# A two-layer local-attention network with a gated side branch: the w2 matmuls spread anew, both w1 remainders in one matmul group, and the prologue's loads in a new order

### What is the reference?

```python
xn = layernorm(x)
s = attn(xn)                     # banded attention (span 256, no softmax), then layernorm
h = xn
for l in range(2):               # two layers
    q, k, v = split(shift(h) @ wqkv[l], 3)         # 8 heads of 64; windows of 512
    q, k = rotary(l2norm(q) * qs, l2norm(k) * ks)
    h = h + local_attention(q, k, v) @ wo[l]       # a window sees itself and the one before
    a, g = split(layernorm(shift(h)) @ w1[l] + b1[l], 2)   # 2 x 2730 columns
    h = h + (a * gelu(g)) @ w2[l] + b2[l]
out = x + s * silu(h)
```

### Which lines change?

The 42 live columns of a in pair 21 move to columns 64 to 105 of the first half of that pair's w1 tile, behind the 42 of g, so that pair 21 is one group of 8 matmuls. The gelu then reads partitions 0 to 63 and writes 64 to 127, and the multiply works on 64 to 127; w2's last 42 rows move to match, and the lower half of ffn's last slice is zeroed once. fill_edges takes two w2 matmuls out of each score chunk with a PV group (18 of 80 per step); the four later places get 14, 16, 4 and 80 instead of 6, 16, 8 and 66. The squares for the statistics have four buffers instead of two. Of the w2 results that are added during the LayerNorm, the first three go between its slices. In the prologue the x tiles of window 1 are loaded before the first window is spilled; GpSimd waits for two of them before it casts wo, and casts the first four w1 tiles and wqks only at slot 12, when all four are there.

```diff
+LAST = (PAIRS - 1) * 128
+    w1p[:, :, 0, LAST + 64:HID + 64] = w1[:, :, LAST:HID]
+    w1p[:, :, 1, LAST:] = 0.0
...
-    w2p[:, 0:HID] = w2
+    w2p[:, 0:LAST] = w2[:, 0:LAST]
+    w2p[:, LAST + 64:HID + 64] = w2[:, LAST:]
...
+LATE_AT = (1, 2, 4)
...
 def fill_edges(n):
-    per = [80 // (4 * nch(n))] * (4 * nch(n)) if 0 <= n < NSTEP else []
-    rest = [6, 16, 8, 66] if per else [176]
+    per = []
+    if 0 <= n < NSTEP:
+        for j in range(4 * nch(n)):
+            p, ci = divmod(j, nch(n))
+            full = 20 // nch(n)
+            per.append(full - 2 if p and ci in pv_slot(n) else full)
+    rest = [14, 16, 4, 80] if per else [176]
...
-    ysq = [at(f"ysq{i}", [128, 512], BF16, R1 + 10240 + 1024 * i) for i in range(2)]
+    ysq = [at(f"ysq{i}", [128, 512], BF16, R1 + (10240, 11264, 4096, 5120)[i]) for i in range(4)]
...  sp_prog
         sp_tab(sp, 0)
-        sp_spill(sp, 0)
         for s in range(-1, NSTEP):
...
                     sp_x(sp, m, 0)
                     sp_x(sp, m, 1)
+                if s < 0:
+                    sp_spill(sp, 0)
...  pool_prog
-        pool_wo(pl, 0)
-        for r in range(3):
-            pl.dma_start(out=dr["wqks"][0, r], in_=dr["wqkv"][0, r]).then_inc(d_cq, 16)
-        for k in range(4):
-            pool_w1(pl, k)
...
+        for i in range(2):
+            pl.wait_ge(d_xr[i], 16)
+        pool_wo(pl, 0)
...
+                if n == 0 and k == 12:
+                    for i in range(2):
+                        pl.wait_ge(d_xr[i], 32)
+                    for kk in range(4):
+                        pool_w1(pl, kk)
+                    for r in range(3):
+                        pl.dma_start(out=dr["wqks"][0, r], in_=dr["wqkv"][0, r]).then_inc(d_cq, 16)
...  pe_pair
+            if k == PAIRS - 1:
+                mm.then_inc(pe_w1, 2)
+                break
             mm.then_inc(pe_w1, 1)
...  act_pair
+        else:
+            act.activation(out=gel[k % 2][64:128, :], in_=PS[0:64, 2 * (k % 2), :], func=AF.Gelu,
+                           bias=b1_c(s // NW, 0, k)[0:64, :]).then_inc(a_ge, 1)
...  dve_slot
+            else:
+                if s == 0:
+                    dve.memset(ffn[0:64, k, :], 0.0)
+                dve.scalar_tensor_tensor(out=ffn[64:128, k, :], in0=PS[64:128, 2 * (k % 2), :],
+                                         scalar=b1_c(s // NW, 1, k)[64:128, :],
+                                         in1=gel[k % 2][64:128, :],
+                                         op0=ALU.add, op1=ALU.mult).then_inc(v_ff, 1)
...  dve_prog
             for i in range(5):
-                if i == 1 and late:
-                    dve_yc(dve, s, late[0])
-                if i == 4 and late:
-                    dve_yc(dve, s, late[1])
+                if i in LATE_AT and late:
+                    dve_yc(dve, s, late[LATE_AT.index(i)])
                 dve_lnk(dve, n, i)
```

More of the change, by code:

```diff
@@ L98, in _pack_params @@
     b1p[:, 1, 0:HID] = b1[:, 0:HID]
+    b1p[:, 0, LAST + 64:HID + 64] = b1[:, HID + LAST:]
+    b1p[:, 1, LAST + 64:HID + 64] = b1[:, LAST:HID]
     b1c = b1p.reshape(2, 2, PAIRS, 128).transpose(3, 0, 1, 2).reshape(128, 2 * 2 * PAIRS)
@@ L782, in pe_stats @@
             pe.wait_ge(a_ysq, n * 8 + kc + 1)
-            pe.matmul(out=PS[:, 5, :], lhsT=ones_m[:], rhs=ysq[kc % 2][:],
+            pe.matmul(out=PS[:, 5, :], lhsT=ones_m[:], rhs=ysq[kc % 4][:],
                       start=(kc == 0), stop=(kc == NKC - 1)).then_inc(pe_st, 1)
@@ L982, in act_pair @@
             act.wait_ge(v_ff, K - 1)
-        act.activation(out=gel[k % 2][:], in_=PS[:, 2 * (k % 2), :], func=AF.Gelu,
-                       bias=b1_c(s // NW, 0, k)).then_inc(a_ge, 1)
+        if k < PAIRS - 1:
+            act.activation(out=gel[k % 2][:], in_=PS[:, 2 * (k % 2), :], func=AF.Gelu,
+                           bias=b1_c(s // NW, 0, k)).then_inc(a_ge, 1)
+        else:
+            act.activation(out=gel[k % 2][64:128, :], in_=PS[0:64, 2 * (k % 2), :], func=AF.Gelu,
+                           bias=b1_c(s // NW, 0, k)[0:64, :]).then_inc(a_ge, 1)
     def act_chunk(act, n, j):
@@ L1016, in act_ln @@
             act.wait_ge(v_y, n * 8 + kc + 1)
-            if kc >= 2:
-                act.wait_ge(pe_st, n * 8 + kc - 1)
-            act.activation(out=ysq[kc % 2][:], in_=hv(kc, w, 0, 512), func=AF.Square
+            if kc >= 4:
+                act.wait_ge(pe_st, n * 8 + kc - 3)
+            act.activation(out=ysq[kc % 4][:], in_=hv(kc, w, 0, 512), func=AF.Square
                            ).then_inc(a_ysq, 1)
@@ L1185, in dve_slot @@
                 dve.wait_ge(pe_w2, s * 8)
-            dve.scalar_tensor_tensor(out=ffn[:, k, :], in0=PS[:, 2 * (k % 2) + 1, :],
-                                     scalar=b1_c(s // NW, 1, k), in1=gel[k % 2][:],
-                                     op0=ALU.add, op1=ALU.mult).then_inc(v_ff, 1)
+            if k < PAIRS - 1:
+                dve.scalar_tensor_tensor(out=ffn[:, k, :], in0=PS[:, 2 * (k % 2) + 1, :],
+                                         scalar=b1_c(s // NW, 1, k), in1=gel[k % 2][:],
+                                         op0=ALU.add, op1=ALU.mult).then_inc(v_ff, 1)
[5 more added lines that the diff above has]
+                                         in1=gel[k % 2][64:128, :],
+                                         op0=ALU.add, op1=ALU.mult).then_inc(v_ff, 1)
         if n >= NSTEP:
@@ L1374, in dve_prog @@
             for i in range(5):
-                if i == 1 and late:
-                    dve_yc(dve, s, late[0])
-                if i == 4 and late:
-                    dve_yc(dve, s, late[1])
+                if i in LATE_AT and late:
+                    dve_yc(dve, s, late[LATE_AT.index(i)])
                 dve_lnk(dve, n, i)
-            for c in late[2:]:
+            for c in late[len(LATE_AT):]:
                 dve_yc(dve, s, c)
```

### What does the profiler show before the change?

How to read it: one execution, slowest core, us unless ns; L and a number is a source line. 1 busy time by engine, 2 the same in 40 slices (tenths; PEclk the granted TensorE clock), 3 DMA queues, 4 the chain that set the end, 5 groups by cost and what they waited for, 6 DMA issues and landing times.

```text
span 3592.9 us, 48079 instructions; the slowest of 8 cores (3579.0 to 3592.9 us)
## 1 busy us (share of the span) xinstructions
PE 3168.5 (88%) x15754; PEld 1405.4 (39%) x15754; DVE 1550.6 (43%) x2334; ACT 1524.1 (42%) x2163; POOL 591.5 (16%) x649
## 2 busy tenths in 40 slices
PE   1477889898998989999999999999999997999996
PEld 0133333333343433434344444444444443444443
DVE  1453444444353534343434343535353432136557
ACT  1443435344444434443444434343434342145656
POOL 2140211203040302121203030303030301000000
PEclk7589999999999999999999999999999999999997
DMA  9159663646455563634333333333333325313222
GB/s 163 53 138 201 171 168 120 159 152 139 151 147 141 154 155 105 177 111 144 120 123 118 117 121 114 124 113 128 126 116 134 107 102 188 129 48 106 94 83 100
DMA packets 109808, 463.60 MB, mean 129 GB/s; under 512 B 12320, under 2 KB 20640, under 8 KB 100768
## 3 DMA queue, kind: packets, MB, share of 16 engines
q1 hardware_dynamic: 102480, 407.62, 33.2%
q0 software_dynamic: 7088, 52.90, 10.1%
HBM read 470.43 MB, written 72.35 MB: 151 GB/s over the span
## 4 chain that ended last, share of the span: by engine, by line
PE 67%; DVE 9%; DMA 8%; ACT 7%; issue 7%; another core or an unknown queue 1%; POOL 0%; DVEq 0%; ACTq 0%; SPq 0%; POOLq 0%
PE ps L654 30%; PE ps L676 8%; PE ps L759 7%; PE ps L862 6%; DMA w1sl<-w1s 5%; PE ps L739 4%; PE ps L772 3%; DVE efd L1273 3%; PE ps L865 2%; PE ps L720 2%; DVE o_asm L1254 2%; ACT pT L998 1%; PE ps L883 1%; PE ps L897 1%
## 5 line engine op out<-in xcount | busy, mean ns | idle before, releaser
L654 PE MATMUL ps<-h2n,w1sl 128*128 128x512 bf16 x5632 | 1298.4, 385 | 136.4 <-DMA w1sl<-w1s 78.9
L654 PEld LDWEIGHTS ps<-h2n,w1sl 128*128 128x128 bf16 x5632 | 548.4, 99 | 787.3 <-issue 184.9
L759 PE MATMUL ps<-ffn,w2sl 128*128 128x512 bf16 x2816 | 670.7, 381 | 14.6 <-DMA w2sl<-w 11.2
L1186 DVE SCALAR_TENSOR_TENSOR ffn<-ps,c_cols,gel 128x512 bf16<-128x512 f32 x352 | 264.1, 750 | 774.9 <-PE ps L654 584.5
L983 ACT ACTIVATE gel<-ps,c_cols 128x512 bf16<-128x512 f32 x352 | 242.1, 688 | 556.3 <-PE ps L654 555.3
L759 PEld LDWEIGHTS ps<-ffn,w2sl 128*128 128x128 bf16 x2816 | 261.5, 98 | 332.4 <-issue 63.0
L998 ACT ACTIVATE pT<-ps,negm 128x1024 bf16<-128x1024 f32 (+3 forms) x312 | 325.7, 1079 | 133.9 <-PE ps L720 133.5
L629 POOL TENSOR_TENSOR efp<-yh,rs 128x512 f32<-128x512 bf16 x48 | 75.8, 1579 | 1602.2 <-DVE nb L1370 1602.2
L575 POOL TENSOR_TENSOR t<-qc,tab 128x512 f32<-128x512 bf16 x128 | 162.8, 1272 | 654.6 <-ACT qc L924 426.8
L1244 DVE TENSOR_TENSOR pT<-pT,c_mask_pf 128x512 bf16<-128x512 bf16 (+1 forms) x312 | 113.3, 363 | 290.8 <-ACT pT L998 289.6
L862 PE MATMUL ps<-xnT,W 128*128 128x512 bf16 x1024 | 230.8, 379 | 1.2 <-DVE yh L1262 1.2
(11 more groups left out here) (134 smaller groups left out, 3052.9 us busy)
## 6 DMA issues: line engine op xcount, KB each, us to landing
w1sl<-w1s SPq DMA_DIRECT2D x330, 512.0 KB, 3.6
w2sl<-w2s SPq DMA_DIRECT2D x120, 704.0 KB, 4.4
W<-wqks SPq DMA_DIRECT2D x45, 1024.0 KB, 8.7
x<-x SPq DMA_DIRECT2D x32, 512.0 KB, 3.6
out<-x SPq DMA_DIRECT2D x32, 512.0 KB, 2.6
xr<-x SPq DMA_DIRECT2D x28, 512.0 KB, 6.1
w1sl<-w POOLq DMA_DIRECT2D x22, 512.0 KB, 9.6
w1s<-w1sl SPq DMA_DIRECT2D x22, 512.0 KB, 8.4
```

The lines of the kernel that those rows point to most:

```text
L654: mm = pe.matmul(out=PS[:, 2 * (k % 2) + ga, :], lhsT=w1sl[K % 4][:, kc, ga * 128:(ga + 1) * 128], rhs=h2n[:, kc, :], start=(j == 0), stop ...
L759: mm = pe.matmul(out=PS[:, c % 2, :], lhsT=w2sl[C % 2][:, fk, :], rhs=ffn[:, fk, :], start=(fk == 0), stop=(fk == PAIRS - 1))
L1186: dve.scalar_tensor_tensor(out=ffn[:, k, :], in0=PS[:, 2 * (k % 2) + 1, :], scalar=b1_c(s // NW, 1, k), in1=gel[k % 2][:], op0=ALU.add, op ...
```

### How fast was the old version?

| what | value |
|---|---|
| times of three runs | 3598.13, 4019.76, 4047.1 us (median 4019.76) |
| profiled execution: time; span of its slowest core | 3594.53 us; 3592.9 us |
| spans of the 8 cores; granted TensorE clock | 3579.0 to 3592.9 us; 0.955 to 0.959 |
| busy: TensorE, VectorE, ScalarE, GpSimd | 88%, 43%, 42%, 16% |
| TensorE busy in the first eight fortieths of the span (tenths) | 1 4 7 7 8 8 9 9 |
| transfer engines busy in the same (tenths) | 9 1 5 9 6 6 3 6 |
| chain of work that ended last | PE 67%, DVE 9%, DMA 8%, ACT 7%, issue 7% |

### What was expected?

The prediction took TensorE, busy for 88% of the span, to bound the kernel. Its terms, 45 + 27 + 30 = 102 us off 3598.13 us, gave 3496 us, 2.8% less; range 3455 to 3540 us.

### What happened to the run time?

The edit saved 3.9% of the run time.

| | before | changed |
|---|---|---|
| times | 3598.13, 3595.93 us | 3458.53, 3455.75, 3454.83, 3456.91 us |
| median of them | 3597.0 us | 3456.3 us |
| profiled execution: time; span | 3594.53 us; 3592.9 us | 3458.53 us; 3456.9 us |
| busy: TensorE, VectorE, ScalarE, GpSimd | 88%, 43%, 42%, 16% | 90%, 45%, 44%, 17% |

The ratio is 0.9609, 95% interval 0.9586 to 0.9632: 141 us less. The forecast was 3496 us, 102 us less.

What follows compares the result with a forecast made beforehand.

Steps and rivals of the forecast that it cites:

- The prologue: Before the first matmul on xnb: x tiles loaded ahead of the casts remove about 45 us of TensorE's 55.1 us stop.
- The packing: Last pair of 16 steps: 8 of 16 matmuls go, 128 in all, 29.5 us by the rows, 27 us taken.
- The steps' waits: In the steps, the new spread of w2 matmuls shortens TensorE's waits by 30 us together.
- Cover for the LayerNorm: Behind the statistics: 14 more w2 matmuls per step take 30 us off the h2n waits of 42.8 us.
- Cover ahead of the last PV group: Ahead of the last PV group: eight more matmuls shorten the o_asm waits by 10 us.
- emptier chunks waiting for the exponentials: Score chunks: eighteen fewer matmuls bring TensorE nearer to ScalarE's exponentials, whose 15.6 us of waits may grow by 10 us.
- The strongest way to a slower kernel: Step 0 and chunks: late casts return 45 us, bare chunks cost 64 us, giving 3635 us; chance of slower 0.03.

### Why was the prediction right in direction and 39 us short?

The change made the kernel 141 us faster (ratio 0.9609, interval 0.9586 to 0.9632); 102 us were forecast, 3496 against 3456.3 us, which is at the very edge of the stated range (3455 to 3540 us). **The main cause is the new dealing of the w2 matmuls together with the four buffers for the squares: put back together as before, with packing and prologue kept, the kernel took 85 us more (3541 us).** With the prologue's old order put back alone it took 37 us more (3493.5 us), with the last pair in two groups again 27 us more (3481 and 3485 us).

- *The prologue, forecast 45 us: the mechanism right, 8 us too high.* TensorE's wait for the normalised x tile of the next window went from 55.1 to 11.2 us. The forecast took the 12.5 us from the landing of the x tile to the matmul as all that stays; its own rows then give 55.1 - 12.5 = 42.6 us and not 45. That the wait left is near 12.5 us is luck: the tile now lands at 29.0 us and its matmul starts 31.4 us later. The first QKV matmul starts at 38.7 instead of 34.4 us (34.1 us with the old order put back), as the last of the QKV weights lands later, and from there to the matmul on xnb it takes 21.7 us, since ScalarE takes up the tile's statistics only at 45.05 us, behind its work on the first QKV units. The postponed casts cost step 0 little: 195.8 us, against 193.3 us with the old order (medians of the cores). The Trainium skill, "DMA: Bandwidth & Descriptors", section "Issuing engines are not separate DMA queues", says that transfers started by different engines run on the same 16 engines and interleave; the trace agrees: the first x tile, started by SyncE, landed 55.1 us after its issue behind all the casts that GpSimd had started, and 25.1 us after it beside the three QKV casts. The tiles were also issued 28.5 us earlier, and no run parts the two causes.

- *The packing, forecast 27 us: right.* 27 us measured, for 128 matmuls, 16 fewer groups; in layer 1 the waits on the LayerNorm, the exponentials and the attention's output stayed within 3.1 us of where they were. The rows gave 29.5 us, and the forecast took 27 without saying why: that it hit to the microsecond is luck.

- *The steps' waits, forecast 30 us net: the step that failed, with 85 us measured.* It had three terms, and a fourth, the squares' buffers, was missing.
  - Cover for the LayerNorm, forecast 30 us: about right. The waits on the LayerNorm's output h2n fell from 42.8 to 5.4 us (26 waits in 15 steps before; the forecast counted some 13 steps). With 14 matmuls moved from behind the statistics to ahead of the last PV group, and the late additions (the w2 results that are added during the LayerNorm) in their old places, the kernel took 34 us more and those waits were back at 39.9 us. The 14 matmuls are free behind the statistics: from there through the 22 pairs a step of layer 1 takes 115.1 us with them and 115.2 us without.
  - Cover ahead of the last PV group, +10 us, and emptier chunks waiting for the exponentials, -10 us (PV: the attention weights times v): the sizes were wrong, and the two do not cancel. With 8 matmuls taken from ahead of the last PV group, and 9 put back into the chunks, the kernel took 39 us more. The waits on the exponentials did grow, from 15.6 to 33.6 us. Yet with 16 matmuls less, 3.5 us of work at 0.216 us, the chunks became 2.2 us shorter per step. The stretch from the last chunk to wo, with 6 matmuls more, became 0.65 us shorter: there TensorE stands waiting for the attention's output o_asm, so the matmuls cost no time, and without them the longer wait was in many steps followed by a fall of the granted clock from 2.4 to 1.2 GHz for 3.4 us. In the run with 8 fewer the stretch took 11.39 us, as with them, in the steps whose clock stayed up, and 12.97 us in those whose clock fell.
  - Step 0, in no term of the forecast: with the whole spread undone it took 206.4 us, as against 195.8 us (medians of the cores), and TensorE waited there 6.4 instead of 0.7 us for w2 tiles still being cast. With the 9 matmuls put back it took 204.9 us, with 6.1 us of these waits.
  - The squares' buffers, forecast nothing: 20 us. With two buffers again, and all else as changed, the kernel took 3477.3 us, 21 us more (12 us by the ratio to the kernel before on the same chip). The forecast does not name them; the waits on the squares that the profile of the kernel before lists come to 3.6 us. The statistics took 4.48 us per step before and 3.24 us after, for the same 16 matmuls; the gaps lie under the drawn length of 0.38 us of matmuls that can start every 0.216 us, and count as busy. 1.24 us x 16 = 20 us. The Trainium skill, "Trainium Kernel Development and Optimization", section "Performance Expectations", calls matmul busy time a bad metric for how close a kernel is to roofline, because matmuls are pipelined; the trace of the kernel before agrees, with 1.24 of 4.48 us lost in a stretch drawn as nearly all busy.

  The three runs add to 34 + 39 + 21 = 94 us where putting all back at once cost 85. Their edits do not add up to the old spread either: the 14 matmuls went ahead of the last PV group and not where they came from, and only 9 of 18 went back into the chunks. What each place is worth by itself, and what the late additions are worth, is not shown.

- *The strongest way to a slower kernel*, late casts and bare chunks: neither came. The forecast priced it at 3635 us. The chunks are shorter by 2.2 us per step, and step 0 is faster than before, not slower.

### What carries over to other kernels?

Filling work is worth what it covers: find for each place the wait that it shortens and move the filling until the waits are level, for here 16 matmuls fewer in the stretch of the score chunks, 3.5 us of work at 0.216 us, shortened it by 2.2 us, while 6 matmuls more in the stretch of the last PV group and 14 more behind the statistics lengthened nothing. Where short matmuls alternate with another engine's results, compare their start-to-start times with the spacing of an unbroken run of matmuls; the tables of busy and idle time hide gaps shorter than a drawn matmul. In a prologue, order the transfers by the time of first use: two 0.5 MB tiles issued late and behind casts kept TensorE waiting for 55 us, and the new order was worth 37 us.

### What was not expected of the hardware?

In layer 1 the granted clock rose from 0.99 to 1.00 of 2.4 GHz (windows of 1399 and 1344 us). The trace's clock records give 24 us at 1.2 GHz in that stretch before (median of the cores) and none after; none with the packing, the prologue or the squares' buffers undone; 10 us with 14 matmuls taken from behind the statistics, 10 us with 8 taken from ahead of the last PV group, and 19 us with the whole spread undone. The clock fell right behind TensorE's longer waits. In that stretch of the kernel before, on the core of its page, it fell six times, for 3.4 us each: 0.2 to 1.3 us after TensorE had come out of a wait of 2.0 to 3.1 us, three times for h2n and three times for o_asm. Over the eight cores 49 of 53 falls came behind such a wait, of 2.0 to 4.1 us. With 8 matmuls taken from ahead of the last PV group all 22 falls came behind a wait of 2.0 to 2.5 us for o_asm; in the changed kernel, where the longest waits for h2n and o_asm in that stretch are 0.7 and 1.7 us, there was none.

What a fall costs can be read within one kernel, as the same wait was not always followed by one. With the 8 matmuls taken away, 19 of 56 steps had a fall and took 171.75 us, and the other 37 took 170.11 us, with a wait as long: 1.6 us for a fall. In the kernel before, the 43 steps with a fall took 176.06 us and the 13 without 174.87 us (medians). Why the same wait is followed by a fall in one step and not in the next stays open.
